# Attention with layer norm and a ternary MLP on one core: the diagonal term goes into the row's slot, and the input row is added to it by an accumulating DMA

## The chip, the core and the metric

The kernel runs on one core of a Trainium2 chip. The metric is the device time of one execution in microseconds (us). The engines are TensorE (PE), VectorE (DVE), ScalarE (ACT), GpSimd (POOL) and SyncE (SP), which here only issues DMAs. A tile is 128 partitions by 512 float32, 256 KiB, unless it is said otherwise.

## The reference, cut to what matters

For each of 8 batches of 1024 rows with 512 features:

```python
qkv = x @ W_qkv + b_qkv
q, k, v = jnp.split(qkv, 3, axis=-1)
A = softmax(where(mask, q k^T / sqrt(d), -inf))          # causal
C = w0 * v_prev + w1 * v + w2 * v_next                   # v shifted by one row
out = A @ C - diag(A)[:, None] * (w2 * v_next)
x = layernorm(x + out)
x = layernorm(x + ffn(x))                                # ternary weights, GELU
```

The term `diag(A) * (w2 * v_next)` and the input `x` in the first residual are what the change is about.

## The kernel before, in words

Attention runs batch by batch (`batches`, a loop over the first seven batches and the last one written out behind it), and the MLP follows in chunks of 512 rows. Inside a batch the rows are eight tiles of 128 (i = 0 to 7), and all engines walk through eight iterations `it` in an order written out by hand; semaphores are all that ties them together. The main steps are:

- PE: v of tile it+3 (`v_tile`), every fourth iteration the product y (`y_half`, four pieces), transposes of the probabilities of tile it-1, scores of tile it, and `values` of tile it-2 (A times C). The PSUM banks 6 and 7 (`main_ps`) are shared in turn by v, y and values. PE waits for `main_taken` before it writes one again.
- DVE: takes y and v out of PSUM, `row_scales` (1/sum and the diagonal of A, L795 to L801), `row_max`, `c_add` (two steps with two SBUF inputs, L825 and L829), and `residual(i)`, L842, which adds the row slot to values(i) in iteration i+2 and takes the statistics. `normalize` (L260) follows an iteration later. Everything on the DVE is in one order, so a wait at the residual holds up what is behind it: c_add, c_low and v_out of the next iteration.
- ACT: yT_hi, `probs_hi`, `scale_diag` (L676), exp of the scores (L642), c_hi. In the last batch it also sums the absolute weights (`sum_abs`, L685) out of a stream that SP loads (`stream`, L454).
- POOL: `taps_of(i)` (three steps: v_prev times w0 at L719, v_next times w2 at L722, their sum at L725), `rest(i)` (L733: slot plus the scaled v_next), and `inv_std` (L738, L741).
- SP: stores v to a scratch in HBM (`store_v`, L359) and reads it back shifted by one row (`shifts`, L363), loads the next xT (L354), loads the input rows (`load_rows`, L437) and stores the normalized rows (`store`, L441).

`rows` has four slots, tile i uses slot i % 4. Before: SP loads the input tile into the slot once the store of tile i-4 has landed (`x1_stored`). ACT scales v_next in its own slot by the negative diagonal. POOL adds the two (`rest_ready`). The DVE's residual waits for that and for values(i).

ACT runs scale_diag(i) in iteration i+1. POOL's order in an iteration is inv_std(it-3), rest(it-1), taps_of(it+1).

Of the kernel before, what the change touches and what calls it, by code (L numbers as in the profile page):

```python
# [23 lines left out]
ALU = mybir.AluOpType  # L24
# [8 lines left out]
NT = S // P  # L33
# [79 lines left out]
def build(nc, x, xT, wqT, wkT, wk, wv, bq, bv, taps, w1T, b1, w2T, b2, ident, causal, out):  # L113
# [149 lines left out]
    def attention(block):  # L263
# [50 lines left out]
        coef_ready = sem("coef_ready")  # L314
        rows_loaded = sems("rows_loaded", 4)
        diag_scaled = sem("diag_scaled")
        rest_ready = sem("rest_ready")
        bn_done = sem("bn_done")
# [29 lines left out]
        def _(sp):  # L348
# [17 lines left out]
            def shifts(b, i):  # L366


                sp.wait_ge(v_stored[i % 2], (b * (NT // 2) + i // 2 + 1) * 16)
                load_shifted(b, i, -1, v_prev, prev_landed)  # L370
                if i >= 5:

                    sp.wait_ge(rest_ready, b * NT + i - 4)
                if i:
                    load_shifted(b, i - 1, 1, v_next, next_landed)
                if i == NT - 1:

                    sp.wait_ge(rest_ready, b * NT + i - 3)
                    load_shifted(b, i, 1, v_next, next_landed)

            def batch(b, last):
# [4 lines left out]
                shifts(b, 1)  # L386
                load_rows(b, 2)
                store_v(b, 2)
                shifts(b, 2)
                load_rows(b, 3)  # L390
                for it in range(NT):
# [6 lines left out]
                    if it + LEAD < NT:  # L398
                        store_v(b, it + LEAD)
                        shifts(b, it + LEAD)  # L400
                    if it >= 4:
                        load_rows(b, it)
                    if last and it == NT - 2:
# [14 lines left out]
                if last:  # L418

                    wait_full(sp, b, ("av", NT - 1))  # L420
                    load_w2(range(NWQ // 2, NWQ))
                else:
                    for i in range(2):
                        load_rows(b + 1, i)
                store(b, NT - 2)
                store(b, NT - 1)

            def load_w2(pieces):
                for q in pieces:
                    f = slice(q * KF // NWQ, (q + 1) * KF // NWQ)  # L430
                    sp.dma_start(w2_raw[:, f, :], w2_view[:, f, :]).then_inc(w2_loaded[q], 16)

            def load_rows(b, i, first=False):
                if not first:

                    sp.wait_ge(x1_stored[i % 4], (b * 2 + i // 4) * 16 + FREE)
                sp.dma_start(rows[:, i % 4, :], x_tiles[b * NT + i]).then_inc(rows_loaded[i % 4], 16)  # L437

# [34 lines left out]
            sp.dma_start(tap_row[:], taps.partition_broadcast(P)).then_inc(taps_loaded, 16)  # L473
            for i in range(2):
                load_rows(0, i, first=True)
            sp.dma_start(b1_col[:], b1).then_inc(mlp_loaded, 16)
# [138 lines left out]
        def _(act):  # L615
# [56 lines left out]
            def scale_diag(b, i):  # L672

                act.wait_ge(tap_step, b * (3 * NT) + 3 * i + 3)
                act.wait_ge(coef_ready, b * NT + i + 1)
                act.activation(v_next[:, i % 4, :], v_next[:, i % 4, :], ACT.Copy,  # L676
                               scale=neg_diag[:, i:i + 1]).then_inc(diag_scaled, 1)
# [36 lines left out]
        def _(pool):  # L714
# [13 lines left out]
            def rest(b, i):  # L728


                pool.wait_ge(diag_scaled, b * NT + i + 1)
                pool.wait_ge(rows_loaded[i % 4], (b * (NT // 4) + i // 4 + 1) * 16)
                pool.tensor_tensor(rows[:, i % 4, :], rows[:, i % 4, :], v_next[:, i % 4, :], ALU.add).then_inc(  # L733
                    rest_ready, 1)

# [34 lines left out]
        def _(dve):  # L770
# [66 lines left out]
            def residual(b, i):  # L837

                s, _ = main_use(("av", i))
                wait_full(dve, b, ("av", i))  # L840
                dve.wait_ge(rest_ready, b * NT + i + 1)
                dve.scalar_tensor_tensor(out=rows[:, i % 4, :], in0=main_ps[s], scalar=inv_sum[:, i:i + 1],  # L842
# [437 lines left out]
```

## Time and profile before

| | |
|---|---|
| median of 3 runs | 1763.04 us (1762.9 to 1763.06) |
| the profiled execution | 1763.74 us, of which the span is 1761.9 |
| busy in the span | PE 99%, DVE 73%, POOL 32%, ACT 28% |
| mean granted TensorE clock | 0.996 |
| hardware DMA queue q1 | 170.56 MB, 28.8% of 16 engines |
| attention, MLP | to about 822 us, the rest |

The matmul records overlap: a 128x512 matmul is listed with 0.39 us, but in an unbroken stretch one starts every 0.23 us, and the busy share counts the time covered. So the page's busy share says how little PE stands still, not how fast it works. A batch inside the loop takes 98.7 us from one to the next, and the same operations come in it at the same distances.

Times in a timeline are microseconds from the start of the span. "Landing" is the time from the issue of a DMA until its semaphore shows all of it.

### The profile page before, as it was taken

To read this page: it belongs to the slowest core of one execution; us is meant where nothing else is said; L and a number is where in the kernel's file an instruction comes from. 1 tells how busy PE (TensorE), PEld (TensorE's weight loads), DVE (VectorE), ACT (ScalarE), POOL (GpSimd) and SP (SyncE) were. 2 spreads that over 40 slices of the span, in tenths; PEclk is the share of its full clock that TensorE was granted. 3 is DMA by queue.
4 is the path that set the end of the run, shared out by engine and by line. 5 is a ranking of instruction groups with operands and counts; after the bars stand their busy time and mean duration, and the time that the engine had idled before them with its cause. 6 is when DMAs were issued, how large, how long until landed. Compare 5 with 4: busy or idle time off the path is not lost.

```text
span 1761.9 us, 23417 instructions
## 1 busy us (share of the span) xinstructions
PE 1736.9 (99%) x8018; PEld 1448.2 (82%) x8018; DVE 1280.0 (73%) x2346; ACT 501.4 (28%) x839; POOL 570.3 (32%) x587
## 2 busy tenths in 40 slices
PE   8999999999999999899999999999999999999998
PEld 7888888888888888688888888888888888888886
DVE  6777868687777968479966677677766776777674
ACT  4333323233333323255312222222222222221221
POOL 3645555463645555263220112011201120112110
PEclk9999999999999999899999999999999999999999
DMA  7534252433524252478011111111110212021201
GB/s 254 168 102 137 95 174 94 143 131 107 165 97 140 93 183 84 148 234 302 23 52 49 48 48 71 50 46 57 62 67 28 71 48 71 24 71 48 71 0 48
DMA packets 97473, 171.98 MB, mean 98 GB/s; under 512 B 7074, under 2 KB 23714, under 8 KB 96932
## 3 DMA queue, kind: packets, MB, share of 16 engines
q1 hardware_dynamic: 96868, 170.56, 28.8%
q10 hardware_dynamic: 576, 1.05, 0.2%
q8 instruction: 16, 0.26, 0.1%
q14 instruction: 13, 0.11, 0.0%
HBM read 121.25 MB, written 50.34 MB: 97 GB/s over the span
## 4 chain that ended last, share of the span: by engine, by line
PE 91%; DVE 5%; DMA 2%; issue 1%; ACT 1%; POOL 0%; SPq 0%; DVEq 0%; POOLq 0%
PE psum L491 37%; PE psum L1048 26%; PE psum L1062 26%; PE psum L526 2%; DMA v_rows<-v 1%; DVE c_sum L829 1%; DVE v L790 1%; DVE c_sum L825 1%; DVE diag_junk L796 0%; DMA stage<-w1T_in 0%; DVE neg_max L820 0%; DVE rows L842 0%; DVE bn L846 0%; PE psum L599 0%; DVE psum L818 0%
## 5 line engine op out<-in xcount | busy, mean ns | idle before, releaser
L1062 PE MATMUL psum<-w2t,hid_hi 128*128 128x512 f32 x1024 | 398.5, 389 | 0.9 <-DVE hid_lo L1182 0.9
L1048 PE MATMUL psum<-x1T_hi,weights 128*128 128x512 f32 x1024 | 398.9, 390 | 0.0
L1048 PE MATMUL psum<-x1T_lo,weights 128*128 128x512 f32 x1024 | 398.4, 389 | 0.0
L1062 PE MATMUL psum<-w2t,hid_lo 128*128 128x512 f32 x1024 | 398.4, 389 | 0.0
L1100 ACT ACTIVATE hid<-psum,b_col 128x512 f32<-128x512 f32 x256 | 176.6, 690 | 707.0 <-PE psum L1048 707.0
L1180 DVE CAST hid_hi<-hid 128x512 fp32r<-128x512 f32 x240 | 115.9, 483 | 239.2 <-ACT hid L1100 238.4
L1062 PEld LDWEIGHTS psum<-w2t,hid_hi 128*128 128x128 f32 x1024 | 192.0, 188 | 41.5 <-issue 1.5
L1062 PEld LDWEIGHTS psum<-w2t,hid_lo 128*128 128x128 f32 x1024 | 192.4, 188 | 40.0
L1048 PEld LDWEIGHTS psum<-x1T_hi,weights 128*128 128x128 f32 x1024 | 192.2, 188 | 40.1 <-DVE weights L255 0.4
L1048 PEld LDWEIGHTS psum<-x1T_lo,weights 128*128 128x128 f32 x1024 | 192.1, 188 | 39.8
L1131 POOL TENSOR_TENSOR var_eps<-mean_var,pool_const 128x1 f32<-128x1 f32 x64 | 22.3, 348 | 564.9 <-DVE mean_var L1196 564.9
L1182 DVE TENSOR_TENSOR hid_lo<-hid,hid_hi 128x512 fp32r<-128x512 f32 x256 | 192.3, 751 | 10.4 <-ACT hid_hi L1104 2.2
L491 PE MATMUL psum<-weights,xT_hi 128*128 128x512 f32 x512 | 167.9, 394 | 9.2 <-DVE yT_lo L780 9.2
L491 PE MATMUL psum<-xT_hi,weights 128*128 128x512 f32 x512 | 160.9, 390 | 1.5 <-DVE v L790 1.5
L1167 DVE STREAM_TRANSPOSE x1T<-x_in 32x512 f32<-32x512 f32 x224 | 157.3, 702 | 6.5
L1127 POOL TENSOR_TENSOR stage<-stage,b_row 128x512 f32<-128x512 f32 x64 | 87.7, 1397 | 217.3 <-DMA stage<-x_scratch 172.9
L733 POOL TENSOR_TENSOR rows<-rows,v_next 128x512 f32<-128x512 f32 x64 | 84.7, 1324 | 173.5 <-ACT v_next L676 171.6
L491 PE MATMUL psum<-xT_hi,yT_hi 128*128 128x512 f32 (+2 forms) x384 | 135.8, 354 | 0.0
L491 PE MATMUL psum<-xT_hi,yT_lo 128*128 128x512 f32 (+2 forms) x384 | 131.0, 341 | 0.0
L491 PE MATMUL psum<-xT_lo,yT_hi 128*128 128x512 f32 (+2 forms) x384 | 130.8, 341 | 0.0
L491 PEld LDWEIGHTS psum<-weights,xT_hi 128*128 128x128 f32 x512 | 97.3, 190 | 30.2 <-DVE yT_lo L780 10.0
L491 PEld LDWEIGHTS psum<-xT_hi,weights 128*128 128x128 f32 x512 | 96.1, 188 | 24.1 <-issue 4.2
(101 smaller groups left out, 2743.6 us busy)
## 6 DMA issues: line engine op xcount, KB each, us to landing
stage<-xT_in SPq DMA_DIRECT2D x32, 512.0 KB, 4.8
rows<-x_in SPq DMA_DIRECT2D x64, 256.0 KB, 3.0
v_rows<-v SPq DMA_DIRECT2D x64, 256.0 KB, 2.0
v_prev<-v_rows SPq DMA_DIRECT2D x64, 256.0 KB, 2.6
v_next<-v_rows SPq DMA_DIRECT2D x64, 256.0 KB, 3.0
x_scratch<-rows SPq DMA_DIRECT2D x64, 256.0 KB, 2.1
stage<-x_scratch SPq DMA_DIRECT2D x16, 1024.0 KB, 5.6
out<-stage SPq DMA_DIRECT2D x15, 1024.0 KB, 4.3
```

What stands on the lines that cost most here:

```text
L491: mm = pe.matmul(dst, w, r, start=(n == 0), stop=(n == len(pairs) - 1))
L526: mm = pe.transpose(tr_ps[s][:, (j % 4) * P:(j % 4 + 1) * P], probs[:, i % 2, j * P:(j + 1) * P], identity[:])
L733: pool.tensor_tensor(rows[:, i % 4, :], rows[:, i % 4, :], v_next[:, i % 4, :], ALU.add).then_inc(rest_ready, 1)
L790: dve.tensor_tensor(v[:, it % 4, :], main_ps[s], bv_row[:], ALU.add).then_inc(main_taken[s], 1)
L1048: mm = pe.matmul(main_ps[f % 2], w1t[:, d, f * P:(f + 1) * P], part[:, u, d, :], start=(d == 0 and part is x1T_hi), stop=(d == KD - 1 and ...
L1062: mm = pe.matmul(out_ps[t], part[:, f % 4, t * P:(t + 1) * P], w2t[:, f, :], start=(f == 0 and part is hid_hi), stop=(f == KF - 1 and part ...
L1100: act.activation(hid[:, f % 2, :], main_ps[f % 2], ACT.Gelu, bias=b1_col[:, f:f + 1]).then_inc(gelu_done[f % 2], 1)
L1127: pool.tensor_tensor(x1[:, u, t, :], x1[:, u, t, :], b2_row[:], ALU.add).then_inc(biased, 1)
L1131: pool.tensor_tensor(var_eps[:, t:t + 1], mean_var[:, t, 1:2], pool_const[:, 0:1], ALU.add).then_inc(var2_done, 1)
L1167: dve.transpose(x1T[r * Q:(r + 1) * Q].rearrange("p k (t g i) -> p t k g i", g=P // Q, i=Q)[:, :, :, g, :], x1_in[g * Q:(g + 1) * Q].rearr ...
L1180: dve.tensor_copy(hid_hi[:, f % 4, :], hid[:, f % 2, :]).then_inc(hid_hi_done, 1)
L1182: dve.tensor_tensor(hid_lo[:, f % 4, :], hid[:, f % 2, :], hid_hi[:, f % 4, :], ALU.subtract).then_inc(hid_ready[f % 2], 1)
```

## The change

The input row is not loaded by SP any more, and POOL does not add it. Instead:

- ACT's scale_diag writes the scaled v_next into the row slot. For that it waits in addition until the store of tile i-4 has landed (`x1_stored`).
- POOL's rest(i) issues a DMA that reads the input tile from HBM and adds it onto the slot (`accum_op=ALU.add`). POOL goes on to its next step when it is issued.
- The DVE's residual waits for the landing of that DMA (`rows_added`, one semaphore for each slot).
- SP's load_rows is gone, with its waits. Its loads of v_next, which waited for POOL's add (`rest_ready`), wait for ACT's scaling (`diag_scaled`), the last reader of that slot now.

```diff
@@ shifts (SP) @@
                 if i >= 5:
-                    sp.wait_ge(rest_ready, b * NT + i - 4)
+                    sp.wait_ge(diag_scaled, b * NT + i - 4)
                 if i:
                     load_shifted(b, i - 1, 1, v_next, next_landed)
                 if i == NT - 1:
-                    sp.wait_ge(rest_ready, b * NT + i - 3)
+                    sp.wait_ge(diag_scaled, b * NT + i - 3)
                     load_shifted(b, i, 1, v_next, next_landed)
@@ batch (SP) @@
                 shifts(b, 1)
-                load_rows(b, 2)
                 store_v(b, 2)
                 shifts(b, 2)
-                load_rows(b, 3)
                 for it in range(NT):
...
-                    if it >= 4:
-                        load_rows(b, it)
...
-                else:
-                    for i in range(2):
-                        load_rows(b + 1, i)
...
-            def load_rows(b, i, first=False):
-                if not first:
-                    sp.wait_ge(x1_stored[i % 4], (b * 2 + i // 4) * 16 + FREE)
-                sp.dma_start(rows[:, i % 4, :], x_tiles[b * NT + i]).then_inc(rows_loaded[i % 4], 16)
...
-            for i in range(2):
-                load_rows(0, i, first=True)
@@ scale_diag (ACT) @@
                 act.wait_ge(coef_ready, b * NT + i + 1)
-                act.activation(v_next[:, i % 4, :], v_next[:, i % 4, :], ACT.Copy,
+                act.wait_ge(x1_stored[i % 4], (b * 2 + i // 4) * 16 + FREE)
+                act.activation(rows[:, i % 4, :], v_next[:, i % 4, :], ACT.Copy,
                                scale=neg_diag[:, i:i + 1]).then_inc(diag_scaled, 1)
@@ rest (POOL) @@
                 pool.wait_ge(diag_scaled, b * NT + i + 1)
-                pool.wait_ge(rows_loaded[i % 4], (b * (NT // 4) + i // 4 + 1) * 16)
-                pool.tensor_tensor(rows[:, i % 4, :], rows[:, i % 4, :], v_next[:, i % 4, :], ALU.add).then_inc(
-                    rest_ready, 1)
+                pool.dma_start(rows[:, i % 4, :], x_tiles[b * NT + i], accum_op=ALU.add).then_inc(
+                    rows_added[i % 4], 16)
@@ residual (DVE) @@
-                dve.wait_ge(rest_ready, b * NT + i + 1)
+                dve.wait_ge(rows_added[i % 4], (b * (NT // 4) + i // 4 + 1) * 16)
```

## Rows read from the trace of the kernel before

**Rows 1.** The page: busy us (share of the span) x instructions, by engine.
```profile
PE 1736.9 (99%) x8018; PEld 1448.2 (82%) x8018; DVE 1280.0 (73%) x2346; ACT 501.4 (28%) x839; POOL 570.3 (32%) x587
```

**Rows 2.** PE's waits, whole span: who waited for whom, total us, times, longest.
```profile
PE psum L491 <- DVE yT_lo L780: 9.2, 2, 8.6
...
PE psum L491 <- DVE v L790: 1.5, 7, 0.2
```

**Rows 3.** Timeline of PE, batch 2: start, us, instruction [idle before].
```profile
257.27 0.39 PE L491 MATMUL psum<-c_hi,pT_lo 128*128 128x512 f32 x1
257.87 0.47 PE L491 MATMUL psum<-xT_hi,weights 128*128 128x512 f32 x1 [0.21 <-DVE v L790]
```

**Rows 4.** Timeline of the DVE, batch 2, with residual(7) at its end.
```profile
243.97 0.27 DVE L796 CUSTOM_DVE_ANT_0 diag_junk<-probs,identity 128x128 f32<-128x128 f32 x1
...
248.18 1.21 DVE L796 CUSTOM_DVE_ANT_0 diag_junk<-probs,identity 128x128 f32<-128x128 f32 x1
...
250.77 0.74 DVE L842 SCALAR_TENSOR_TENSOR rows<-psum,inv_sum,rows 128x512 f32<-128x512 f32 x1
...
252.38 1.34 DVE L825 TENSOR_TENSOR c_sum<-v,tap_row 128x512 f32<-128x512 f32 x1
253.83 1.58 DVE L829 TENSOR_TENSOR c_sum<-c_sum,v_prev 128x512 f32<-128x512 f32 x1
...
257.04 0.68 DVE L790 TENSOR_TENSOR v<-psum,bv_row 128x512 f32<-128x512 f32 x1
...
316.02 0.75 DVE L842 SCALAR_TENSOR_TENSOR rows<-psum,inv_sum,rows 128x512 f32<-128x512 f32 x1 [0.69 <-PE psum L491]
```

**Rows 5.** Timeline of ACT: scale_diag(0) and (7) of batch 2, (7) of the last.
```profile
244.67 0.72 ACT L676 ACTIVATE v_next<-v_next,neg_diag 128x512 f32<-128x512 f32 x1 [1.09 <-DVE neg_diag L801]
...
307.92 0.72 ACT L676 ACTIVATE v_next<-v_next,neg_diag 128x512 f32<-128x512 f32 x1 [1.24 <-DVE neg_diag L801]
...
813.36 0.72 ACT L676 ACTIVATE v_next<-v_next,neg_diag 128x512 f32<-128x512 f32 x1 [0.44 <-DVE neg_diag L801]
```

**Rows 6.** Timeline of POOL, batch 2: rest(0), v_next of tile 2, taps of tile 3.
```profile
245.47 1.28 POOL L733 TENSOR_TENSOR rows<-rows,v_next 128x512 f32<-128x512 f32 x1 [7.93 <-ACT v_next L676]
...
247.95 1.29 POOL L722 TENSOR_TENSOR v_next<-v_next,tap_row 128x512 f32<-128x512 f32 x1
...
251.88 1.29 POOL L719 TENSOR_TENSOR v_prev<-v_prev,tap_row 128x512 f32<-128x512 f32 x1
253.12 1.74 POOL L722 TENSOR_TENSOR v_next<-v_next,tap_row 128x512 f32<-128x512 f32 x1
```

**Rows 7.** The chain of work that ended last, 698 to 832 us: start, us, what.
```profile
722.47 0.43 SPq L437
...
722.95 4.33 DMA v_rows<-v
...
728.13 0.43 SPq L437
...
728.61 7.40 DMA stage<-w1T_in
```

**Rows 8.** Stretches: length, busy of PE, PEld, DVE, ACT, POOL; clock, DMA share, GB/s.
```profile
17.00:22.00 5.00, 5.00 (x24) 4.14 (x23) 3.88 (x6) 2.88 (x7) 2.66 (x3) 1.00 1.08 374
...
722.00:725.00 3.00, 3.00 (x15) 2.49 (x14) 0.75 (x1) 0.97 (x2) 1.30 (x1) 1.00 0.69 209
...
732.00:736.00 4.00, 0.00 (x0) 0.00 (x0) 0.00 (x0) 0.00 (x0) 1.19 (x1) 0.76 0.90 362
```

**Rows 9.** Timeline of SP at the start: both row loads of batch 0.
```profile
15.63 0.91 SPq L437 DMA_DIRECT2D rows<-x_in  x2
```

**Rows 10.** The page's DMA issues: count, KB each, median us to landing.
```profile
rows<-x_in SPq DMA_DIRECT2D x64, 256.0 KB, 3.0
v_rows<-v SPq DMA_DIRECT2D x64, 256.0 KB, 2.0
```

**Rows 11.** Timeline of SP, last batch: the load of row 7.
```profile
810.86 0.34 SPq L437 DMA_DIRECT2D rows<-x_in  x1
```

More of the change, by code:

```diff
@@ L314, in attention @@
         coef_ready = sem("coef_ready")
-        rows_loaded = sems("rows_loaded", 4)
         diag_scaled = sem("diag_scaled")
-        rest_ready = sem("rest_ready")
+        rows_added = sems("rows_added", 4)
         bn_done = sem("bn_done")
```

## The prediction

> **What bounds the kernel now.** I began with the page's busy line: TensorE (PE) is busy 1736.9 of 1761.9 us, VectorE (DVE) 73%, GpSimd (POOL) 32% [rows 1]. The reader should take from it that no work taken from POOL or the DMA queues counts by its length. It counts only where PE stands still. So the second view is the list of PE's own waits [rows 2]. Two of its entries can be reached by the change: 9.2 us for the y product's low part (one wait of 8.6 us, one of 0.6), and 1.5 us in seven short waits for the DVE's v. The others lie at the first weights and in the MLP. So about 11 us is all there is to win. Third, I followed each of these three back on the chain of waits and the timelines.
>
> *The seven short waits.* There is one in each of the first seven batches, at the same place; I read batch 2. The last matmul of values(1) starts at 257.27 and the next one at 257.87 [rows 3]. Matmuls of this form start 0.23 us apart, so 0.37 us are lost each time, 7 x 0.37 = 2.6 us. PE waits for v_out(6), which the DVE reaches at 257.04 [rows 4]. The DVE is late because its two-input operations run into POOL's. The diagonal reduction takes 0.27 us at 243.97, when POOL is idle, and 1.21 us at 248.18, where it ends with POOL's v_next multiply (247.95 + 1.29 = 249.24). The two c_sum steps at 252.38 and 253.83 take 1.34 and 1.58 us, ending 0.6 us after POOL's operations at 251.88 and 253.12 end [rows 4, 6].
>
> *The 8.6 us wait* comes in the last batch, and its chain runs through the SP queue: a load of the row tile (722.47), the store of v (722.95, landing 4.33 us later), another row load (728.13), and then the 1 MiB weight stream that ScalarE (ACT) needs before it goes on (728.61, 7.40 us) [rows 7]. Two of those links are the load_rows that the change removes.
>
> *The 0.6 us wait* is in batch 0: v is stored and read back while the first loads fill the queues (DMA share 1.08 at 17 to 22 us, 374 GB/s), among them two row loads issued at 15.63 [rows 8, 9].
>
> **The change part by part.**
>
> 1. *64 row loads leave the SP queue (and so do the waits on x1_stored in front of them).* In batches 1 to 6 SP waits for nothing that PE is late for, and I cost them at nothing. What hides them is PE's own work, and the only exposed chain there is the DVE's, above. In the last batch each of the two loads costs 0.48 us from its issue to the next one (722.47 to 722.95, 728.13 to 728.61) [rows 7]: 0.96 us. Their bytes also go. The first, 0.262 MB, is under way with the v store. At the 209 GB/s of 722 to 725 it would be 1.25 us; the store's landing of 4.33 against the page's median of 2.0 for all v stores bounds it at 2.3; the lower end is 0 [rows 7, 8, 10]. I take 0.9. The second lies ahead of the stream: at the 362 GB/s of 732 to 736 it is 0.7 us [rows 8]. Sum 0.96 + 0.9 + 0.7 = **2.6 us**, bounds 1.0 and 4.0. The gap is 8.6, so all of it shows. What is late next is still the stream. The DVE's and POOL's work of that place is over before the stream lands.
>
> 2. *In batch 0* the two row loads are 0.52 MB, at 374 GB/s 1.4 us of a full queue, ahead of the v store and its read-back. The gap is only 0.6 us, and I take all of it: **0.6 us** (bounds 0 and 0.6). After that PE's own order of work is next.
>
> 3. *POOL's 64 adds (1.29 us each) become 64 DMA issues.* The trace has no DMA issued by POOL. The nearest rows are SP's issue of the same load (two in 0.91 us, so some 0.45 each) and the add itself, 1.28 [rows 6, 9]; it could also be longer than the add, and I keep 2.0 as the other end. I take 1.0, nearer to the add, because POOL has so far done its work in software time and not at SP's speed; that is a choice. Then POOL's taps of row 2 start 0.28 us earlier, the diagonal reduction held up by them ends 0.28 earlier, ACT scales row 1 as much earlier, and the second issue saves another 0.28 before the operations at 251.88 and 253.12. The DVE would reach v_out(6) 0.3 to 0.6 us earlier, against a loss of 0.37. I take 0.3 x 7 = **2.1 us**, bounds 0 and 2.6. All other adds stand beside slack; the loads that POOL waits for are untouched.
>
> By the Trainium skill (SBUF — State Buffer, Who interferes with whom), a DVE instruction with two SBUF inputs is held up by a GpSimd instruction that reads SBUF, not by one that only writes it; descriptor generation only writes. The 0.27 against 1.21 us agrees with the first half [rows 4]; no row shows the second. By that rule even an issue of 2 us would leave the DVE's c_sum free, and the sum's third term would be 2.6 instead of 2.1, so 1757.2 in place of 1757.7.
>
> 4. *ACT writes the row slot.* The activation is the same, 0.72 us, with another destination: 0. Its new wait is for x1_stored of the row four earlier. Behind it on ACT are the exp of the next scores and everything PE gets from ACT, so a late one would be dear. But it is met: the tightest place is the last batch, where the store of row 3 goes out behind 4 MiB of weight loads. Its landing released SP's next row load at 810.86, and ACT needs it at 813.36 [rows 5, 11]: 2.5 us to spare. Cost 0, up to 3 us once if that store lands later. SP's v_next loads now wait for ACT and not for POOL's add, which is 1.3 us earlier and not on the path.
>
> 5. *The accumulating DMA itself.* It replaces a load that was complete long before with one that starts only when ACT is done, and the DVE's residual must wait for its landing. This is the dangerous term. ACT ends the diagonal term of row 0 at 244.67 + 0.72 = 245.39; residual(0) starts at 250.77 [rows 4, 5]: 5.4 us. Of the other rows the nearest is row 7, 308.64 to 316.02, 7.4 us. The DVE behind residual(0) has 0.7 us to give, since c_sum at 252.38 waits until 253.12 for POOL anyway, so it decides at 6.1 us. What I expect: 1.0 for POOL's issue, 3.0 for the landing of this load as SP issues it [rows 10], and for reading the slot as well, between 0 and the same bytes again, 0.262 MB at 209 to 374 GB/s [rows 8], 0.7 to 1.2 us. I take 4.7 us, bounds 2.5 (the 2.0 median of v's store plus 0.45) and 7.5 (issue 1.3, twice 3.0, rounded up). At 4.7 it costs **0**.
>
> The Trainium skill (DMA: Bandwidth & Descriptors, Anatomy of one DMA) gives 2.0 us plus bytes/436e3 and, for the first byte on this path, about 1 us. An estimate from it is 2.0 + 0.6 + 1.0 = 3.6 us, which would leave residual(0) on time with more room; the sum would be the same and the slow case below less likely. No row shows it.
>
> **Sum.** 2.6 + 0.6 + 2.1 = 5.3 us. The sum is made against the profiled execution, 1763.74 us (span 1761.9 and 1.8 around it), which lies 0.7 above the median of 1763.04; from the median it gives **1757.7 us**.
>
> **The rivals.**
> - *A: POOL's issue is as long as the add.* At 1.3 us POOL's steps stand where they stood, and so does the 0.37 us in seven batches. What speaks for it: POOL does small things slowly. Left are 2.6 + 0.6 = 3.2 us: 1759.8, and 1762 if the last batch gives only its 1.0. This also holds the case that the bytes now moved at 245 to 250 us, or beside the last batch's weights, give back a microsecond or two once.
> - *B, the other side: the landing takes the place of the add.* The mechanism is the wait of residual(0) on rows_added. Its place is iteration 2 of each of the 8 batches, and it decides above 6.1 us from ACT's end. At 7.5 us, 1.4 us is lost 8 times, 11.2, the seven gaps stay, and the gain of 3.2 goes against it: +8, 1771. At 9 us it would be +20. For it: SP loads a part of xT and moves v just there, the DMA must read two sources, and no such DMA is in the trace. Against it: the plain load lands in 3.0.
>
> **How the numbers follow.** Forecast (1755.5 to 1759.5) 0.47, A (1759.5 to 1763) 0.28, B (above 1765, with 1771 as its middle) 0.25. About 0.2%, 3.5 us, is what a measurement of this kernel can tell from no change. The forecast and a little of A are faster by more than that: 0.48; the rest of A and the mildest of B are within: 0.29; B beyond: 0.23. The range goes from 1755, the far end of terms 1 and 3, to 1774, which leaves the far part of B out. The forecast's own range is 1755.5 to 1759.5.
>
> **What would show it.** In the profile after: PE's wait for yT_lo falls from 8.6 to about 6 us, that of 0.6 us goes; the seven waits for v vanish (A: they stay). The DVE's residual line, which now waits only for PE, must show no wait for a DMA (B: eight waits of 1 us or more, and PE's waits for v grow by as much). The issues on POOL's queue should be near 1 us and the landings under 5. ACT's diagonal line should wait only for neg_diag. The prediction fails if an accumulating DMA takes over 6 us beside the traffic at 245 to 250 us, or if POOL's issue stops the DVE.

## The result: 1.5% slower, and the profile after

| | before | after |
|---|---|---|
| median, us | 1763.03 (1762.90 to 1763.06, 4 runs) | 1789.49 (1788.99 to 1790.19, 4 runs) |
| profiled execution / span, us | 1763.74 / 1761.9 | 1789.51 / 1787.8 |
| granted clock | 0.996 | 0.995 |

The ratio is 1.0154, 95% interval [1.0140, 1.0168]: 26.5 us lost where 5 were forecast to be won, and outside the range.

The page of the kernel after: the busy line (to [rows 1]), the software queue, the chain by engine, GpSimd's new instruction, and its DMA (to [rows 10]).

```profile
PE 1744.4 (98%) x8018; PEld 1447.3 (81%) x8018; DVE 1303.4 (73%) x2346; ACT 501.3 (28%) x839; POOL 541.1 (30%) x587
...
q0 software_dynamic: 9216, 16.78, 6.0%
...
PE 75%; DVE 15%; DMA 4%; issue 3%; ACT 2%; SPq 1%; POOL 0%; DVEq 0%; POOLq 0%; ACTq 0%
...
L717 POOL DMA_DIRECT2D rows<-x_in x64 | 57.4, 897 | 226.8 <-ACT rows L661 221.3
...
rows<-x_in POOLq DMA_DIRECT2D x64, 256.0 KB, 4.6
```

PE's share is 98% against 99%, and the DVE has risen from 1280.0 to 1303.4 us, although it has the same 2346 instructions. The chain that ended last shows it, too: PE 75% and DVE 15% here, and in the kernel before:

```profile
PE 91%; DVE 5%; DMA 2%; issue 1%; ACT 1%; POOL 0%; SPq 0%; DVEq 0%; POOLq 0%
```

GpSimd's issue takes 897 ns, and the DMA lands 4.6 us after it.

PE's waits, to [rows 2]; the columns are total us, times, longest:

```profile
PE psum L475 <- DVE v L774: 14.8, 9, 2.3
PE psum L475 <- DVE yT_lo L764: 10.4, 9, 6.1
...
PE psum L510 <- ACT probs L626: 2.9, 8, 0.6
```

The one long wait, in the last batch, fell from 8.6 to 6.1 us. The others grew: the waits for v from 1.5 to 14.8 us, those for yT_lo from two to nine, and those for probs are new. The loss comes back in every batch. The DVE's last low part of the batch's xT stands at 112.77, 211.49 and 310.22 us in the kernel before, 98.7 apart, and here 102.0 apart. First the kernel before, then the kernel after:

```profile
112.77 2.35 DVE L774 TENSOR_TENSOR xT_lo<-stage,xT_hi 128x1024 fp32r<-128x1024 f32 x2
...
211.49 2.34 DVE L774 TENSOR_TENSOR xT_lo<-stage,xT_hi 128x1024 fp32r<-128x1024 f32 x2
```

```profile
116.41 2.36 DVE L758 TENSOR_TENSOR xT_lo<-stage,xT_hi 128x1024 fp32r<-128x1024 f32 x2
...
218.39 2.36 DVE L758 TENSOR_TENSOR xT_lo<-stage,xT_hi 128x1024 fp32r<-128x1024 f32 x2
```

So each of the first seven batches is 3.3 us longer or a little more. Ahead of the last one, the same instruction stands at 712.61 us before and at 737.02 here, 24.4 later. The last batch adds only 1.3 (the first matmul of the MLP goes from 822.62 to 848.34), since there the shorter wait for yT_lo works against the loss. To see where the time goes, the DVE's groups over the whole span, normalize and the two steps of c_sum; the columns are shapes and count, busy us, mean ns, and idle time before. First the kernel before, then the kernel after:

```profile
L260 DVE TENSOR_SCALAR rows<-rows,mean_var,rstd 128x512 f32<-128x512 f32 x64 | 65.7, 1027 | 3.1 <-POOL rstd L741 3.1
L825 DVE TENSOR_TENSOR c_sum<-v,tap_row 128x512 f32<-128x512 f32 x64 | 72.0, 1125 | 0.0
L829 DVE TENSOR_TENSOR c_sum<-c_sum,v_prev 128x512 f32<-128x512 f32 x64 | 62.5, 976 | 10.5 <-POOL v_prev L725 3.6
```

```profile
L260 DVE TENSOR_SCALAR rows<-rows,mean_var,rstd 128x512 f32<-128x512 f32 x64 | 86.2, 1348 | 3.1 <-POOL rstd L725 3.1
L809 DVE TENSOR_TENSOR c_sum<-v,tap_row 128x512 f32<-128x512 f32 x64 | 77.7, 1214 | 0.0
L813 DVE TENSOR_TENSOR c_sum<-c_sum,v_prev 128x512 f32<-128x512 f32 x64 | 57.8, 904 | 9.5 <-POOL v_prev L710 2.4
```

L704 and L707 are here the two tap multiplications (L719 and L722 before), and L710 is their sum. Now both engines in batch 2, where [rows 4] and [rows 6] stand for the kernel before. First GpSimd, then the DVE (start, us, instruction, idle before):

```profile
253.63 0.91 POOL L717 DMA_DIRECT2D rows<-x_in  x1 [8.02 <-ACT rows L661]
254.27 1.59 POOL L704 TENSOR_TENSOR v_prev<-v_prev,tap_row 128x512 f32<-128x512 f32 x1
255.52 1.57 POOL L707 TENSOR_TENSOR v_next<-v_next,tap_row 128x512 f32<-128x512 f32 x1
257.16 1.30 POOL L710 TENSOR_TENSOR v_prev<-v_prev,v_next 128x512 f32<-128x512 f32 x1
259.01 0.88 POOL L717 DMA_DIRECT2D rows<-x_in  x1 [0.55 <-issue]
259.62 1.59 POOL L704 TENSOR_TENSOR v_prev<-v_prev,tap_row 128x512 f32<-128x512 f32 x1
260.87 1.58 POOL L707 TENSOR_TENSOR v_next<-v_next,tap_row 128x512 f32<-128x512 f32 x1
262.53 1.63 POOL L710 TENSOR_TENSOR v_prev<-v_prev,v_next 128x512 f32<-128x512 f32 x1
...
302.41 0.92 POOL L717 DMA_DIRECT2D rows<-x_in  x1 [1.35 <-ACT rows L661]
303.05 1.60 POOL L704 TENSOR_TENSOR v_prev<-v_prev,tap_row 128x512 f32<-128x512 f32 x1
304.30 1.58 POOL L707 TENSOR_TENSOR v_next<-v_next,tap_row 128x512 f32<-128x512 f32 x1
305.96 1.36 POOL L710 TENSOR_TENSOR v_prev<-v_prev,v_next 128x512 f32<-128x512 f32 x1
```

```profile
255.70 1.55 DVE L780 CUSTOM_DVE_ANT_0 diag_junk<-probs,identity 128x128 f32<-128x128 f32 x1
...
259.02 0.75 DVE L826 SCALAR_TENSOR_TENSOR rows<-psum,inv_sum,rows 128x512 f32<-128x512 f32 x1 [0.32 <-DMA rows<-x_in]
...
260.64 2.37 DVE L809 TENSOR_TENSOR c_sum<-v,tap_row 128x512 f32<-128x512 f32 x1
...
303.15 3.02 DVE L260 TENSOR_SCALAR rows<-rows,mean_var,rstd 128x512 f32<-128x512 f32 x1
```

GpSimd waits 0.63 us from ACT's end (253.00) to the start of the issue, issues for 0.91 and goes on with the taps of the next row. L704 is put down at 1.59 us instead of 1.29; it begins 0.27 us before the issue's record ends, and it overlaps its successor by 0.34. The DVE's normalize arrives at 303.15, just as L704 starts. It does not come in when L707 follows L704 at 304.30; it waits until L707 ends at 305.88, and takes 3.02 us, where it takes 0.54 undisturbed (the mean of kernel 4 below). The c_sum at 260.64 does the same (the boundary is at 260.87, L707 ends at 262.45). In the kernel before, c_sum at 252.38 came in at just this boundary, at 253.12 [rows 4, 6]. Counted on the timelines from 20 to 835 us, and leaving out the splits of xT and x1T, which are as long before: 26 DVE instructions are over 1.8 us here, none before. All 26 arrive while an L704 runs and end 0.2 to 0.6 us after the L707 behind it; in batches 1 to 6 there are the same three, at c_sum and at two normalizes. In what follows such an instruction is called shut out over the boundary, that is, over the moment when L707 follows L704.

### The profile page after: what moved, and what is told of

Its sections match the earlier page's. It is cut to its first block, busy times and chain, and to the rows that moved or that the text cites. A ratio compares the mean times of both kernels' runs of the same rounds, so it can differ in the third digit from the quotient of the medians.

```text
span 1787.8 us, 23319 instructions
## 1 busy us (share of the span) xinstructions
PE 1744.4 (98%) x8018; PEld 1447.3 (81%) x8018; DVE 1303.4 (73%) x2346; ACT 501.3 (28%) x839; POOL 541.1 (30%) x587
## 4 chain that ended last, share of the span: by engine, by line
PE 75%; DVE 15%; DMA 4%; issue 3%; ACT 2%; SPq 1%; POOL 0%; DVEq 0%; POOLq 0%; ACTq 0%
PE psum L1032 26%; PE psum L1046 25%; PE psum L475 22%; DMA rows<-x_in 3%; DVE c_sum L809 3%; DVE rows L260 2%; DVE neg_max L804 2%; DVE rows L826 1%; DVE bn L830 1%; PE psum L510 1%; DVE pT_lo L794 1%; DVE c_sum L813 1%; DVE v L774 1%; ACT probs L626 1%; DVE c_lo L818 1%
## 5 line engine op out<-in xcount | busy, mean ns | idle before, releaser
L475 PE MATMUL psum<-xT_hi,weights 128*128 128x512 f32 x512 | 165.1, 397 | 18.6 <-DVE v L774 14.8
L717 POOL DMA_DIRECT2D rows<-x_in x64 | 57.4, 897 | 226.8 <-ACT rows L661 221.3
```

Source lines behind the costliest of these rows:

```text
L475: mm = pe.matmul(dst, w, r, start=(n == 0), stop=(n == len(pairs) - 1))
L717: pool.dma_start(rows[:, i % 4, :], x_tiles[b * NT + i], accum_op=ALU.add).then_inc(rows_added[i % 4], 16)
```

## The experiments

All are edits of the kernel after or, where that is said, of the kernel before. Times are medians; the ratio is to runs of the kernel before on the same chip, whose medians lay between 1761.9 and 1762.9. Kernels 1, 2 and 11 leave the input row out of the result, kernels 5, 8 and 10 the diagonal term; the others compute the whole.

| kernel | us | ratio [95%] | DVE busy, us | normalize, ns |
|---|---|---|---|---|
| 1 DMA onto a spare tile, landing unread | 1794.7 | 1.0172 [1.0155, 1.0189] | 1311.5 | 1427 |
| 2 no DMA, GpSimd only waits | 1757.3 | 0.9970 [0.9957, 0.9982] | 1247.7 | 801 |
| 3 residual(0) behind c_add(2) | 1783.1 | 1.0103 [1.0085, 1.0121] | 1307.3 | 1367 |
| 4 issue behind the taps | 1806.0 | 1.0241 [1.0223, 1.0258] | 1231.5 | 544 |
| 5 plain DMA | 1776.2 | 1.0086 [1.0069, 1.0102] | 1288.6 | 1166 |
| 6 small operation behind the issue | 1790.2 | 1.0161 [1.0144, 1.0178] | 1304.0 | 1371 |
| 7 mixed order | 1793.3 | 1.0180 [1.0164, 1.0197] | 1238.0 | 549 |
| 8 ACT issues a plain load | 1760.2 | 0.9986 [0.9976, 0.9997] | 1250.9 | 804 |
| 9 wait between the taps | 1769.5 | 1.0036 [1.0022, 1.0050] | 1271.1 | 902 |
| 10 as 9, plain DMA | 1763.6 | 1.0010 [1.0001, 1.0020] | 1263.1 | 879 |
| 11 as 9, landing unread | 1770.8 | 1.0044 [1.0029, 1.0059] | 1282.1 | 936 |
| 12 as 9, residual(0) behind c_add(2) | 1764.7 | 1.0012 [1.0002, 1.0022] | 1281.9 | 905 |
| 13 before, wait between the taps | 1763.5 | 1.0009 [0.9999, 1.0018] | 1284.8 | 1050 |
| 14 before, residual(0) behind c_add(2) | 1762.3 | 1.0002 [0.9993, 1.0011] | 1288.3 | 1031 |
| 15 before, last row loads later | 1760.3 | 0.9988 [0.9978, 0.9997] | 1281.9 | 1014 |
| 16 as 15, and 14's edit | 1762.4 | 1.0003 [0.9994, 1.0012] | 1288.7 | 1028 |
| 17 as 15, GpSimd's adds 1 to 6 behind the taps | 1763.4 | 1.0007 [0.9998, 1.0015] | 1269.3 | 677 |

### The landing, or the issue?

**1. The DMA goes onto a spare tile, and nobody waits for its landing.**

```diff
-                pool.dma_start(rows[:, i % 4, :], x_tiles[b * NT + i], accum_op=ALU.add).then_inc(
-                    rows_added[i % 4], 16)
+                pool.wait_ge(rows_added[i % 2], (b * (NT // 2) + i // 2 + 1) * 16)
+                pool.dma_start(junk[:, i % 2, :], x_tiles[b * NT + i], accum_op=ALU.add).then_inc(
+                    rows_added[i % 2], 16)
...
-                dve.wait_ge(rows_added[i % 4], (b * (NT // 4) + i // 4 + 1) * 16)
+                dve.wait_ge(diag_scaled, b * NT + i + 1)
```

> The kernel after, but the DMA accumulates onto a spare tile that nobody reads and the residual waits for ACT's scaling alone; the input row is left out of the result. GpSimd issues the same DMA at the same place (64, with two plain loads ahead of them at the start). If the loss is the landing (residual(0) waits for it and pushes the DVE past its opening): about 1762, within 2 us of before. If it is the issue on GpSimd (it shifts and packs GpSimd's next two operations, so that the DVE is shut out of c_sum and the normalize step): 1780 to 1788, and the DVE's normalize line keeps its mean near 1.37 us.

1794.7 us. The loss doesn't go with the wait for the landing; it is even 5 us larger, and above the 1780 to 1788 that I had given for the issue. So the landing is not its main cause.

**2. No DMA at all; ACT's new wait, its new destination and SP's new order stay.**

```diff
                 pool.wait_ge(diag_scaled, b * NT + i + 1)
-                pool.dma_start(rows[:, i % 4, :], x_tiles[b * NT + i], accum_op=ALU.add).then_inc(
-                    rows_added[i % 4], 16)
...
-                dve.wait_ge(rows_added[i % 4], (b * (NT // 4) + i // 4 + 1) * 16)
+                dve.wait_ge(diag_scaled, b * NT + i + 1)
```

> The kernel after without the DMA: GpSimd only waits for ACT's scaling and goes on to its taps; the input row is left out of the result. Both theories: back under before, 1755 to 1760, since neither landing nor issue is there, and the last batch's gap stays at 6 us as in the kernel after. If it stayed above 1775, the loss would be in ACT's new wait or in SP's new order, and both theories would fall.

PE's waits of this kernel:

```profile
PE psum L475 <- DVE yT_lo L762: 5.4, 3, 5.0
PE psum L583 <- ACT wk_hi L678: 5.3, 1, 5.3
PE psum L1044 <- DVE hid_lo L1164: 0.9, 1, 0.9
```

1757.3 us: all of the 26 us, and more, lie in the DMA that GpSimd issues, in its issue or its landing. ACT's wait for x1_stored costs nothing; PE has no wait for v left at all.

**5. A plain DMA in place of the accumulating one.**

```diff
-                pool.dma_start(rows[:, i % 4, :], x_tiles[b * NT + i], accum_op=ALU.add).then_inc(
+                pool.dma_start(rows[:, i % 4, :], x_tiles[b * NT + i]).then_inc(
```

> The kernel after with the DMA of GpSimd as a plain load: it overwrites the slot, so the diagonal term is left out of the result. If it is any DMA issued by GpSimd that shuts the DVE out, the time stays at 1785 to 1790 and the normalize step keeps a mean near 1.37 us; if it is the accumulating kind, it comes back to 1757 to 1765. The landing tells what reading the slot costs: 4.6 us median with the accumulate, 3.4 to 4.6 without.

GpSimd's groups of this kernel, and then its DMA on the page:

```profile
L707 POOL TENSOR_TENSOR v_next<-v_next,tap_row 128x512 f32<-128x512 f32 x64 | 86.4, 1350 | 17.0 <-DMA v_next<-v_rows 17.0
L704 POOL TENSOR_TENSOR v_prev<-v_prev,tap_row 128x512 f32<-128x512 f32 x64 | 86.4, 1350 | 51.7 <-DMA v_prev<-v_rows 50.7
...
L717 POOL DMA_DIRECT2D rows<-x_in x64 | 38.8, 606 | 221.7 <-ACT rows L661 217.5 <-issue 4.2
```

```profile
rows<-x_in POOLq DMA_DIRECT2D x64, 256.0 KB, 3.3
```

The accumulating kind costs 0.29 us more at the issue (897 against 606 ns) and 1.3 us more to the landing. But some 14 of the 26 us stay with the plain kind (1776.2 against 1762.3 for the kernel before on that chip), between the two ranges that I had given.

**8. The same plain load, issued by ACT as soon as its row is scaled.**

```diff
                 act.activation(rows[:, i % 4, :], v_next[:, i % 4, :], ACT.Copy,
                                scale=neg_diag[:, i:i + 1]).then_inc(diag_scaled, 1)
+                act.wait_ge(diag_scaled, b * NT + i + 1)
+                act.dma_start(rows[:, i % 4, :], x_tiles[b * NT + i]).then_inc(
+                    rows_added[i % 4], 16)
...
                 pool.wait_ge(diag_scaled, b * NT + i + 1)
-                pool.dma_start(rows[:, i % 4, :], x_tiles[b * NT + i], accum_op=ALU.add).then_inc(
-                    rows_added[i % 4], 16)
```

> The changed kernel, but ScalarE issues the row's load itself, as a plain one that overwrites its slot (so the rows lack the diagonal term), as soon as its scaled row is written; GpSimd only waits for that row. Theory, GpSimd's issue is the cause: VectorE's normalize back at about 800 ns as in the kernel whose GpSimd issues nothing, time 1757 to 1762, if the load lands in under 4 us. Rival, the 128 packets of the load into the row buffers disturb VectorE, whoever issues them: 1776, as with GpSimd's plain load. It also tells how long a load of this size takes from issue to landing without GpSimd: 2.3 us expected, from 3.0 for the loads of the kernel before at a busier moment.

ACT's timeline in batch 2, and the DMA on the page:

```profile
243.68 0.73 ACT L661 ACTIVATE rows<-v_next,neg_diag 128x512 f32<-128x512 f32 x1 [1.18 <-DVE neg_diag L786]
244.56 0.34 ACTq L664 DMA_DIRECT2D rows<-x_in  x1
```

```profile
rows<-x_in ACTq DMA_DIRECT2D x64, 256.0 KB, 2.7
```

1760.2 us, 16 below the plain load of GpSimd, with the same bytes to the same slots in the same stretch. ACT's issue begins 0.15 us after the activation's end and takes 0.34. So it is not the traffic; it is the issue on GpSimd's queue.

### What does the issue do?

**4. The issue behind the next row's taps.**

```diff
-                    if it >= 1:
-                        rest(b, it - 1)
                     if it + 1 < NT:
                         taps_of(b, it + 1)
+                    if it >= 1:
+                        rest(b, it - 1)
```

> The kernel after with GpSimd's two steps of an iteration exchanged: the taps of row it+1 first, the DMA of row it-1 behind them. Nothing but small inv_std steps or a wait then follows an issue, and the taps no longer wait for ACT. Issue theory: the loss goes, 1757 to 1765. Landing theory: the DMA of row 0 goes out no earlier, so residual(0) waits as much or more, 1785 to 1800.

The DVE's waits for the landing; PE in batch 2 after its wait for v, and that stretch (the columns of [rows 8]); then the DVE and GpSimd in batch 1:

```profile
DVE rows L826 <- DMA rows<-x_in: 38.5, 9, 5.7
```

```profile
272.01 0.76 PE L475 MATMUL psum<-xT_hi,weights 128*128 128x512 f32 x1 [3.07 <-DVE v L774]
```

```profile
272.00:280.00 8.00, 7.99 (x23) 6.35 (x24) 4.83 (x12) 2.19 (x4) 6.47 (x8) 0.64 0.71 209
```

```profile
204.80 0.59 DVE L260 TENSOR_SCALAR rows<-rows,mean_var,rstd 128x512 f32<-128x512 f32 x1
205.31 0.68 DVE L809 TENSOR_TENSOR c_sum<-v,tap_row 128x512 f32<-128x512 f32 x1
```

```profile
205.04 0.91 POOL L717 DMA_DIRECT2D rows<-x_in  x1
```

The shut-outs are gone: normalize is back at its undisturbed 544 ns. Yet the time is 1806.0, because the issue now also waits for the taps' loads, and residual for the landing: 38.5 us in nine waits. That is more than both of my theories had allowed. Here the landing does cost, as it stands in the way. PE's clock takes part in it: behind a wait of 3.07 us for v the granted clock is 0.64 in the stretch from 272 to 280 us, a mean of its two levels of 1.2 and 2.4 GHz, where the kernel before has 1.00 from 260 to 280. The mean over the span is 0.987 here and 0.991 in kernel 7, against 0.995. What the clock costs by itself was not measured. The rows at 205 us show something else: during a lone issue (205.04 to 205.95), normalize and the first c_sum step run at 0.59 and 0.68 us, their plain lengths. All 16 first steps of c_sum that meet in this kernel an issue and no other GpSimd operation take 0.68 us. The issue itself does not hold the DVE up. What does are the operations behind it.

**7. Row 0's issue ahead of the taps, the others behind; residual(0) behind c_add(2).**

```diff
-                    if it >= 1:
+                    if it == 1:
                         rest(b, it - 1)
                     if it + 1 < NT:
                         taps_of(b, it + 1)
+                    if it > 1:
+                        rest(b, it - 1)
...
-                    if it in (2, 3):
+                    if it == 3:
                         residual(b, it - 2)
...
-                    if it > 3:
+                    if it > 3 or it == 2:
                         residual(b, it - 2)
```

> The kernel after with GpSimd's taps ahead of the DMA issue in iterations 2 to 7 and behind it in iteration 1, and the residual of row 0 behind the c_add of iteration 2. The DVE should keep the short normalize steps of the run with the taps ahead (mean 0.55 us) and lose its wait of 4 us for the landing of row 0. If both causes, shut-out and landing, are the whole loss: 1755 to 1765. If a third one is left: above 1772.

1793.3 us, far from what I expected: residual(1) takes over the part of residual(0). In batch 2 its DMA is issued at 262.85, and residual(1) can start only at 268.89; PE, which needs the bank that residual frees, waits for it 20.5 us in 8 times.

**6. A 128x1 memset behind each issue, so that a tiny operation comes first.**

```diff
                     rows_added[i % 4], 16)
+                pool.memset(pool_const[:, 2:3], 0.0)
```

> The kernel after with one memset of a 128x1 cell on GpSimd right behind each DMA issue, ahead of the taps. If the taps packed up behind the issue are what gives the DVE no opening, and the small step takes the place of the first of them, some of the loss goes: 1770 to 1782. If it is the later phase of the taps alone that counts, nothing goes or a little is added: 1787 to 1795.

1790.2 us, no change. L704 and L707 still take 1558 ns each.

**9. The second tap multiplication waits for the first one's count.** GpSimd has just finished that one, so the wait only puts an idle moment between the two.

```diff
                 pool.wait_ge(next_landed[i % 4], (b * (NT // 4) + i // 4 + 1) * 16)
+                pool.wait_ge(tap_step, base + 1)
                 pool.tensor_tensor(v_next[:, i % 4, :], v_next[:, i % 4, :], tap_row[:, 2, :], ALU.mult).then_inc(
```

> The changed kernel; the second of GpSimd's tap multiplications waits for the first one's own count, as the tap addition does already. In the changed kernel the second one starts before the first one's record ends (254.27 for 1.59 us, then 255.52; 259.62 for 1.59, then 260.87), so that there is no idle moment between the two, while 0.07 us lie between the second and the addition (257.09 to 257.16), and VectorE's instructions come in there. Theory of the missing gap: most of the 26 us are the gap that a DMA issue in front of the taps closes; with it back, normalize falls from a mean of 1374 ns to about 1050, no VectorE instruction of a batch is over 1.8 us, time 1765 to 1775. Rival, GpSimd's issue itself moves the taps onto VectorE's work, whatever the gap: normalize stays over 1300 ns, time within 3 us of 1789.

GpSimd and then the DVE in batch 2:

```profile
252.24 0.88 POOL L718 DMA_DIRECT2D rows<-x_in  x1
252.85 1.59 POOL L704 TENSOR_TENSOR v_prev<-v_prev,tap_row 128x512 f32<-128x512 f32 x1
254.52 1.64 POOL L708 TENSOR_TENSOR v_next<-v_next,tap_row 128x512 f32<-128x512 f32 x1
```

```profile
254.32 0.68 DVE L810 TENSOR_TENSOR c_sum<-v,tap_row 128x512 f32<-128x512 f32 x1
255.12 1.58 DVE L814 TENSOR_TENSOR c_sum<-c_sum,v_prev 128x512 f32<-128x512 f32 x1
```

```profile
DVE rows L827 <- DMA rows<-x_in: 12.3, 8, 5.4
```

1769.5 us: this one line takes back 20 of the 26.5 us. There are now 0.08 us between L704's end (254.44) and L708's start (254.52; it was L707). c_sum's first step, which arrives at 254.32, comes in there and takes 0.68 us. In all 64 rows that idle moment is there (in the kernel after in 11 of 64), and of the 26 instructions over 1.8 us one is left. Normalize takes 902 ns in the mean, where I had expected 1050.

The boundary can be followed through all kernels. Take the steps of c_sum, the normalizes and the diagonal reductions that start while a first tap multiplication runs, more than 0.05 us before it ends, and are not finished when it ends. Behind an issue, with the second multiplication following directly, every one is held until that has ended too: 39 of 39 in the kernel after, 25 of 25 with the plain load (5), 39 of 39 with the memset in between (6). Behind an add, in the kernel before, 24 of 24 come in at the boundary. So do 6 of 6 in the kernel after where the taps stand behind other taps and not behind an issue, and 35 of 35 behind an issue in kernel 9.

**13. The same wait in the kernel before.** The diff is that of 9.

> The kernel before with the same wait of GpSimd between the two tap multiplications. There their records overlap by 0.05 us (246.71 for 1.29, then 247.95), and VectorE is shut out over the boundary in some rows. If a gap there is worth something by itself, normalize falls from 1043 ns to about 900 and the time to 1758 to 1761; if the gap only counts behind a DMA issue, within 1.5 us of the kernel before.

1763.5 us: without a DMA issue ahead of the taps the wait is worth nothing. Normalize stays at 1050 ns: there was no closed boundary to open.

### What are the remaining 6 us?

**3. In the kernel after, residual(0) behind c_add(2).** The diff is the second part of 7's.

> The kernel after with the residual of row 0 behind the c_add of iteration 2 in the DVE's order, as it already is in iterations 4 to 7: some 3 us more until the landing is needed. Landing theory: nearly all comes back, 1763 to 1768. Issue theory: little, 1780 to 1790, as the DVE still meets GpSimd's packed operations.

1783.1 us, 6.4 less; the DVE's waits for the landing fell from 6.3 us in eight to one of 1.4. But normalize stays at 1367 ns.

**12. The edits of 9 and 3 together.**

> The changed kernel with the wait between GpSimd's tap multiplications (1769.5 by itself) and with residual(0) behind c_add(2) (by itself 6.4 us faster than the changed kernel). VectorE waits there for the landing of rows 12.3 us in 8 times, 5.4 us in one of them. Theory, the rest is the landing: those waits fall to about 2 us and the time to 1763 to 1766. Rival, the rest is GpSimd's issue, which comes whatever the order of VectorE: the time stays within 2 us of 1769.

```profile
DVE rows L827 <- DMA rows<-x_in: 1.5, 1, 1.5
```

1764.7 us; by the ratio 2.1 us above the kernel before, interval 0.4 to 3.9. The wait between the taps and the later residual(0) account for nearly the whole loss against the kernel before. Eleven DVE instructions are over 1.8 us here, but all of them end 0.3 to 0.6 us after L704, so they waited for that one alone. Against kernel 2, in which GpSimd issues nothing, some 7 us are left (ratios 1.0012 and 0.9970); no run takes them apart.

**14. The kernel before with residual(0) later.** The same diff.

> The kernel before with residual(0) behind c_add(2), without any DMA of GpSimd. If the later residual(0) helped the changed kernels (6.4 us alone, 4.7 us with the wait between the tap multiplications) because of the landing, this is within 1.5 us of the kernel before. If VectorE's order is better by itself, 1757 to 1759.

1762.3 us, the same as before: the order of the DVE is worth nothing by itself, so what it gave in 3 and 12 was cover for the landing.

**10. The plain DMA with the wait between the taps.** The edits of 5 and 9.

> The changed kernel with a plain DMA on GpSimd in place of the accumulating one (so the diagonal term is overwritten and missing; 1776.2 by itself) and with the wait between the tap multiplications. If the closed gap is the cause there too, 10 or more of its 13 us go: 1759 to 1766, normalize from 1166 ns to under 950. If a plain issue costs by another way (it is 606 ns long, and the multiplications behind it took 1350 ns instead of 1558, so the gap was less closed), it stays over 1772.

1763.6 us: by the same wait 13 of the plain kind's 14 us go. Its normalize was shut out over the same boundary (means of 1166 and now 879 ns).

**11. The unread landing with the wait between the taps.** The edits of 1 and 9.

> The kernel whose DMA accumulates onto a spare tile that nobody reads, so that residual doesn't wait for a landing (1794.7 by itself; the rows lack the input's term), with the wait between the tap multiplications. Theory of the gap: it too comes down by 20 us or more, to 1762 to 1772, with normalize from 1456 ns to about 900. Theory that the landing makes the remaining 6 us: at the low end, 1762 to 1765, below 1769.5. Rival: near 1775 or above, if the spare tile's form has another cost.

1770.8 us, 24 below 1. That supports 9, but it misses the low end that I had given it. The form with the spare tile costs 5 us more than the kernel after (1794.7 against 1789.5), and I don't know by what; GpSimd has 16.5 us of idle time before its issues there that no event explains, against 5.5 in the kernel after (226.8 less 221.3). So this run says nothing on the last 5 us.

### The last batch, and the search for a faster version

**15. The kernel before; the row loads 2 and 3 of the last batch go out behind the stream's first pieces.**

```diff
-                load_rows(b, 2)
+                if not last:
+                    load_rows(b, 2)
...
-                load_rows(b, 3)
+                if not last:
+                    load_rows(b, 3)
...
+                    if last and it == 0:
+                        load_rows(b, 2)
+                        load_rows(b, 3)
```

> The kernel before with one change: in the last batch the loads of rows 2 and 3 stand behind the first two pieces of the weight stream in SP's queue. This is the first term of the prediction by itself (2.6 us): 1759.5 to 1761, and PE's longest wait for yT_lo falls from 8.6 to about 6 us.

1760.3 us, 2.1 below its runs of the kernel before. PE's long wait fell from 8.6 to 5.6 us.

**16. This and residual(0) later.**

> The kernel before with its last batch's row loads 2 and 3 behind the first pieces of the stream (2.1 us faster by itself), and with residual(0) behind c_add(2). If the order of VectorE is worth nothing by itself, 1760 to 1761, as with the loads alone; if it is worth its 4 us, 1756 to 1758.

1762.4 us, outside both ranges: the 2 us of 15 did not come back, the long wait is 6.8 us here. So 15 is the only kernel with the whole computation that came out below the kernel before, by 0.12% [0.03, 0.22], and that is not firm.

**17. This and GpSimd's additions 1 to 6 behind the next taps** (the first part of 7's diff, in the kernel before).

> The kernel before, with its last batch's row loads 2 and 3 behind the first pieces of the stream (worth 2.1 us by itself in an earlier run), and with GpSimd's row additions 1 to 6 behind the next row's taps, the one of row 0 ahead. Theory of the shut-outs: GpSimd's order decides whether its operations come packed onto VectorE's normalize, so that falls from 1043 to about 600 ns as it did in the changed kernel with this order (550), and here no landing is waited for, only an addition of 1.3 us: 1752 to 1758. Rival: the addition comes 2.6 us later, behind two taps that wait for their loads, and residual waits for it: 1765 to 1775, waits of VectorE for GpSimd's rows.

1763.4 us. Normalize falls as expected, to 677 ns, but the time doesn't, and it lies between my two ranges: PE waits once 3.5 us for residual, while its waits for v fall from 1.5 to 0.3 us. So in the kernel before what GpSimd adds to the DVE's normalize is hardly on the path.

## Why the prediction was wrong

**The step that failed is the third, GpSimd's adds becoming DMA issues.** It stood in the sum as a gain of 2.1 us, bounds 0 and 2.6, and the runs put it at a loss of about 20. The duration of the issue was well estimated (1.0, measured 0.90). Missed were two things. The issue starts 0.6 us after ACT's end, where the add started 0.08 after; so its record ends 1.5 us after ACT (add: 1.36), the second tap multiplication starts 2.5 us after ACT in both kernels, and nothing moves forward. And I read the boundaries between GpSimd's operations in [rows 4, 6] as places where the DVE comes in, whatever stands ahead of them. Behind a DMA issue the boundary between the two tap multiplications is shut: all 26 long instructions of the kernel after wait for the second one's end, and with an idle moment there (9, 10, 11) 20, 13 and 24 us come back. The gain that I had counted on exists where GpSimd really has nothing to do in that place: in kernel 2 PE's waits for v are gone, and it takes 1757.3 us. I named "POOL's issue stops the DVE" as what would make me wrong; it stops it by way of its successors. I gave it no price and no chance, and the bounds had no loss in them, although no row showed a DMA issued by GpSimd. That is the real fault: a term with no row behind it was bounded at 0 on the side of the loss.

By the Trainium skill (SBUF — State Buffer, Who interferes with whom), generating descriptors does not hold up a DVE instruction with two SBUF inputs; the page gives this as an inference. The rows at 205 us in kernel 4 agree (0.68 us during an issue). My conclusion from it, that c_sum would be free and the term 2.6 us, did not hold: c_sum is held up by the tap multiplications behind the issue, which do read SBUF.

**Term 1, the row loads out of SP's queue in the last batch,** was right: 2.6 forecast, the gap fell from 8.6 to 6.1 us, and kernel 15 gained 2.1 by that alone. In kernel 16 it didn't show, so it is at the limit of what can be measured.

**Term 2, batch 0,** gave nothing. The wait is 0.35 us instead of 0.59, but PE goes on at 38.48 us, as before at 38.51: what it waited for came no earlier.

**Term 4, ACT's write and its wait,** cost nothing, as forecast (kernel 2).

**Term 5, the landing.** Forecast 4.7 us from ACT's end, decided at 6.1. In batch 2 it is 253.00 to 259.02, 6.0 us: 0.63 until the issue, 5.4 to the landing. It lay within the bounds, 1.3 over my value, and exactly at the edge. I had left out the start of the issue, and the second reading, put at 0.7, costs 1.6: in batch 2 the same DMA lands after 3.7 us in its plain kind (kernel 5). In the last batch, beside the weight loads, it was out of bounds: ACT ends at 771.14, the issue starts at 771.44, and the landing takes 9.2 us, 9.5 from ACT's end. The DVE waits 4.2 us for it there, and 5.4 in kernel 9. Term 4 of the prediction considers this batch for ACT's wait, term 5 leaves it out. The landing cost 0.3 us of the DVE's time in most other batches in the kernel after, where the DVE was late anyway, and some 5 us in all where it was not (9 against 12, with 14 as control). Rival B had this mechanism, with 8 and 20 us; as a cause of the 26 us it is refuted by kernel 1.

The prediction's estimate from the Trainium skill (DMA: Bandwidth & Descriptors, Anatomy of one DMA), 3.6 us, adds 1 us for the first byte to a formula that the page gives for a whole DMA. Without it the estimate is 2.6 us, and the trace does not agree with either: from issue to landing the 64 DMAs took 3.8 us at least and 4.6 in the median.

**Rival A** (an issue as long as the add, 1759.8) was nearer to GpSimd's timing, but it too held the DVE's shut-outs constant.

## What to carry to other kernels

A DMA issued by GpSimd is priced by what it does to GpSimd's next operations and to the DVE instructions that meet them, not by its 0.6 to 0.9 us. Look for DVE instructions of two or three GpSimd operations' length, and try one wait on GpSimd's own count between two operations before the order is given up. Where a term has no row in the trace, its range must reach below nothing as well as above.

## What the runs showed of the hardware

- In the loop over batches an issue on GpSimd's queue that waits only for ACT starts 0.63 us after ACT's end (ACT's own: 0.15); in the last batch, which is written out behind the loop, 0.30 (ACT's: 0.03). Only the loop's 56 issues have two register instructions ahead of them. It takes 606 ns for a plain load of 128x512 float32, 897 for an accumulating one (ACT: 0.34 us). Issue to landing, medians: 2.7 us from ACT, 3.3 from GpSimd, 4.6 accumulating; the longest, in the last batch beside the weight loads, took 7.7, 7.2 and 9.2.
- Behind such an issue the DVE isn't let in between two GpSimd operations that follow each other directly; behind an add it is (39 of 39 against 0 of 24). This holds for normalize, with one tile from SBUF, as for c_sum with two. Overlapping records are no sign of it by themselves: with the accumulating kind the two overlap by 0.33 us in the median, with the plain kind by 0.05, and in the kernel before by 0.04. An idle moment of 0.08 us opens the boundary. Why it is shut is open; a tiny operation in front (6) doesn't open it.
